# Issuing the gathers of the chosen rows inside the selection's program, and taking the rows half by half

## The chip, the cores and the metric

One core of one Trainium2 chip. The metric is the device time of one execution in microseconds; times given for a kernel are medians of several executions.

## The reference, cut to what matters

The input is 2048 rows of 512 numbers (float32). Four layers follow each other, each adding its result to its input: a gated linear attention; a mixture of 16 experts, two for each row; a linear attention with 16 heads; and a layer that touches only chosen rows. Of that last layer, in short:

```
h      = layernorm(x)                        # of all 2048 rows
score  = h @ w_router
idx    = sort(top_k(score, 256))             # the 256 chosen rows
sel    = h[idx]
q,k,v  = rmsnorm(sel) @ wq + bq, ... wk + bk, ... wv + bv
q,k    = rope(q, idx), rope(k, idx)
x1     = sel + softmax(causal(q k^T)) v @ wo
mlp    = silu(rmsnorm(x1) @ w_gate) * (rmsnorm(x1) @ w_up) @ w_down
out    = x + h, and for chosen rows x[idx] + gate * (x1 + mlp) + (1 - gate) * sel
```

## The kernel before

`linear_attention` (L1503) ends with the selection. Its rows are handled in four blocks of 512. Each block's rows, with their normalised copy, score and inverse root mean square, are stored to DRAM as `rows_kept` (L1580: 2048 rows of 1026 numbers, semaphore `rows_stored`); the sum of both is stored to the output (L1589). Scores are compared with each other to find how many are higher (L1811 on VectorE, L1649 and L1655 on ScalarE, counted by TensorE at L1686). TensorE and VectorE then turn this into the numbers of the 256 chosen rows: 16 one-hot tiles (L1869) multiplied at L1752, copied out at L1873 and L1876, converted to integers in `k.token` at L1879, the last instruction of VectorE's program. POOL (GpSimd) has only the bias sums (L1604) and small powers in this program; SyncE's last duty is the output stores.

`selected_layer` (L1913) is the next program, the last. The 256 chosen rows are two halves of 128 rows (ST = 2), one on each partition.

- POOL (L1987 to L1997) waits for `rows_stored`, then gathers by `k.token`: two indirect DMAs of 128 rows of 4104 bytes from `rows_kept` into `sel` (L1989), both on the semaphore `rows_in`, and two of 128 rows of 1 KB of cosines and sines into `turn` (L1994).
- SyncE (L1969, L1970) loads five small things on one semaphore, `small_in`: ln1, ln2, the q and k biases, and b_v, broadcast over the partitions. Then it feeds the ring of weight chunks (L1978); the first eight chunks of 512 KB have been loaded during the program before.
- VectorE (L2236) waits for both halves, writes `xs`, the rows times their inverse root mean square (L2238, one instruction for each half), then signals once.
- TensorE (L2122) waits for that, transposes `xs` in eight 128x128 pieces (`turn_rows`, L2107) into two banks, each holding two column groups of both halves, then the turns (L2128, four pieces), and waits for `ht_out` before the projections of k (`features`, L2117), and all that follows.
- ScalarE (L2036) waits for both halves, computes the gate's sigmoid, waits for all five small loads (L2038), and copies the two banks scaled by ln1 into `ht` (`spread`, L2018, four instructions), then the turns (L2042).

Of the kernel before, what the change touches and what calls it, by code (L numbers as in the profile page):

```python
# [8 lines left out]
ALU = mybir.AluOpType  # L9
# [6 lines left out]
P = 128  # L16
T = 2048
D = 512
NT = T // P
KT = D // P  # L20
NB = 4
# [8 lines left out]
SEL = 256  # L30
ST = SEL // P
HD = 128
NHQ, NHK = 16, 8
FF = 2048
FFT = FF // P
ROW = 2 * D + 2
# [176 lines left out]
def sems(k, prefix, names):  # L213
    return {n: k.sem(f"{prefix}_{n}") for n in names.split()}
# [1288 lines left out]
def linear_attention(k):  # L1503
# [47 lines left out]
    for n in range(NB):  # L1551
        for i in range(BT):
            tasks.append(("out", n, i))
            if n + 1 < NB and i % 2 == 0:
# [1 line left out]
    ring = Ring(k.sem, "attention", [5, 6, 7], tasks)  # L1556
    s = sems(k, "attention", """router_in rows_in den_out inverse_out out_t kvo_out ln_stats
             ln_rstd rms_out shift_out norm_out score_out diagonal_out broadcast chosen placed place_out onehot_out found
             number_out base_out sign_out bank_read""")
    k.rows_stored = k.sem("rows_stored")  # L1560
    k.chunk_in = [k.sem(f"chunk_in{i}") for i in range(SLOTS)]
    compared_out, counted = ({e: k.sem(f"{what}_{e}") for e in ("dve", "act")} for what in ("compared", "counted"))
# [7 lines left out]
    with nc.Block() as block:  # L1570
# [23 lines left out]
        @block.gpsimd  # L1594
        def _(pool):
            pool.tensor_copy(number, c(k, "number").rearrange("p (a b) -> p a b", b=2)).then_inc(s["number_out"], 1)

            def bases(n):
                for i in range(BT):
                    t = n * BT + i  # L1600
                    pool.wait_ge(s["norm_out"], t + 1)
                    if t >= 2:
                        pool.wait_ge(k.base_in[t % 2], 16 * (t // 2))
                    pool.tensor_tensor(base[:, t % 2, :], rows[:, t, 0:D], rows[:, t, D:2 * D],  # L1604
                                       ALU.add).then_inc(s["base_out"], 1)

            for n in range(NB + 1):
                if n:
                    pool.wait_ge(s["ln_stats"], n)
                    pool_done(pool, pool.tensor_scalar(ve, mv[:, :, 1], 1.0, 1e-5, ALU.mult, ALU.add))  # L1610
                    pool.tensor_tensor(rstd, ve, c(k, "neghalf")[:, 0:BT], ALU.pow).then_inc(s["ln_rstd"], 1)
                    rms = rows[:, (n - 1) * BT:n * BT, 2 * D + 1]
                    pool.wait_ge(s["ln_rstd"], n)
                    pool_done(pool, pool.tensor_tensor(mean_square, mv[:, :, 1], rstd, ALU.mult))
                    pool_done(pool, pool.tensor_tensor(mean_square, mean_square, rstd, ALU.mult))
                    pool_done(pool, pool.tensor_scalar(mean_square, mean_square, 1.0, 1e-6, ALU.mult, ALU.add))
                    pool.tensor_tensor(rms, mean_square, c(k, "neghalf")[:, 0:BT], ALU.pow).then_inc(s["rms_out"], 1)
                if n >= 2:
                    bases(n - 2)
            bases(NB - 1)  # L1620

        @block.scalar
        def _(act):
# [133 lines left out]
        def _(dve):  # L1757
            def done(ins):
                dve_done(dve, ins)
# [116 lines left out]
                ins = dve.scalar_tensor_tensor(found[:, a:a + 1], ps[:, 6 + a, 1:2], float(P), found[:, a:a + 1],  # L1876
                                               ALU.mult, ALU.add)
            done(ins)
            done(dve.tensor_copy(k.token, found))  # L1879

# [21 lines left out]
def hidden_of(sel, j):  # L1904

    return sel[:, j, D:2 * D]
# [6 lines left out]
def selected_layer(k):  # L1913

    nc, io, ps = k.nc, k.io, k.ps
    put = Place(k.arena, 0, k.arena_size)
    sel, xs, ht, kt = put(ST, ROW), put(ST, D), put(KT, SEL), put(NHK, SEL)
    v, b_v, raw, qt = put(ST, NHK * HD), put(NHK * HD), put(2, 2, SEL), put(2, 2, SEL)
    turn, cosine, t1, t2 = put(ST, 2 * P), put(2, SEL), put(2, SEL), put(2, SEL)
    prob, prob_t, attn = [put(2, 3 * P) for _ in range(2)], put(2, 3 * P), put(4, SEL)  # L1920
    silu, hid = put(2, 2, SEL), put(3, 2, SEL)
    x1, x1s, rest, fin, junk = put(ST, D), put(ST, D), put(ST, D), put(ST, D), put(D)
# [25 lines left out]
    for i in range(NHK):  # L1948
        tasks += [("gate", i), ("up", i)]
    ring = Ring(k.sem, "last", [2, 3, 4, 5, 6, 7], tasks)  # L1950
    s = sems(k, "last", """rows_in small_in xs_out ht_out turns_in turn_out raw_out roped
             v_out masked exp_out prob_out pt_out attn_out wo_done x1_out rms2_in rms2_out x1s_out h2_out silu_out
             hid_out down_done fin_out out_stored kt_out gate_out""")
    chunk_in = k.chunk_in
# [3 lines left out]
    def bank(task):  # L1958
        return ps[:, ring.bank(task), :]
# [4 lines left out]
    with nc.Block() as block:  # L1964
# [15 lines left out]
        @block.gpsimd  # L1980
        def _(pool):
            def rsqrt(count, ready, out):
                pool.wait_ge(ready, count)
                pool_done(pool, pool.tensor_scalar(ms, ss, 1.0 / D, 1e-6, ALU.mult, ALU.add))
                pool.tensor_tensor(rstd, ms, c(k, "neghalf")[:, 0:ST], ALU.pow).then_inc(out, 1)

            pool.wait_ge(k.rows_stored, 16 * NB)  # L1987
            for j in range(ST):
                pool.indirect_dma_start(  # L1989
                    out=sel[:, j, :], out_offset=None, in_=k.kept[:, :],  # L1990
                    in_offset=bass.IndirectOffsetOnAxis(ap=token[:, j:j + 1], axis=0), bounds_check=T - 1,
                    oob_is_err=False).then_inc(s["rows_in"], 16)
            for j in range(ST):
                pool.indirect_dma_start(  # L1994
                    out=turn[:, j, :], out_offset=None, in_=io["turns"],
                    in_offset=bass.IndirectOffsetOnAxis(ap=token[:, j:j + 1], axis=0), bounds_check=T - 1,
                    oob_is_err=False).then_inc(s["turns_in"], 16)  # L1997
            rsqrt(1, s["rms2_in"], s["rms2_out"])
            for i in range(2):

                pool.wait_ge(k.base_in[i], 16 * (NT // 2))
            for j in range(ST):
                pool.wait_ge(s["fin_out"], j + 1)
                pool.indirect_dma_start(  # L2004
                    out=io["out"], out_offset=bass.IndirectOffsetOnAxis(ap=token[:, j:j + 1], axis=0),
                    in_=fin[:, j, :], in_offset=None, bounds_check=T - 1,
                    oob_is_err=False).then_inc(s["out_stored"], 16)
            pool.wait_ge(s["out_stored"], 16 * ST)

        @block.scalar  # L2010
        def _(act):
# [21 lines left out]
                act.wait_ge(s["raw_out"], r + 1)  # L2033
                act.sem_inc(ring.empty(task), 1)

            act.wait_ge(s["rows_in"], 16 * ST)  # L2036
            act.activation(gate, sel[:, :, 2 * D], ACT.Sigmoid).then_inc(s["gate_out"], 1)
            act.wait_ge(s["small_in"], 16 * 5)  # L2038
            for a in range(2):
# [54 lines left out]
        def _(pe):  # L2094
# [6 lines left out]
            def turn_rows(name, x):  # L2101
                for a in range(2):
                    ring.free(pe, (name, a))
                    for b in range(2):
                        m = a * 2 + b
                        for j in range(ST):
                            mm = pe.transpose(bank((name, a))[:, b * SEL + j * P:b * SEL + (j + 1) * P],  # L2107
                                              x[:, j, m * P:(m + 1) * P], ident)
                    mm.then_inc(ring.filled, 1)
# [9 lines left out]
                                       start=(j == 0), stop=(j == KT - 1))  # L2119
                mm.then_inc(ring.filled, 1)  # L2120

            pe.wait_ge(s["xs_out"], 1)  # L2122
            turn_rows("xT", xs)
            pe.wait_ge(s["turns_in"], 16 * ST)
            ring.free(pe, ("turnT",))
            for b in range(2):
                for j in range(ST):
# [89 lines left out]
        def _(dve):  # L2217
# [15 lines left out]
                done(dve.tensor_tensor(t2[hi], x[lo], si[lo], ALU.mult))  # L2233
                dve.tensor_tensor(out, t1, t2, ALU.add).then_inc(s["roped"], 1)

            dve.wait_ge(s["rows_in"], 16 * ST)  # L2236
            for j in range(ST):
                ins = dve.tensor_scalar(xs[:, j, :], hidden_of(sel, j), sel[:, j, 2 * D + 1:ROW], None, ALU.mult)  # L2238
            ins.then_inc(s["xs_out"], 1)
            dve.wait_ge(s["gate_out"], 1)  # L2240
            dve.tensor_scalar(left, gate, -1.0, 1.0, ALU.mult, ALU.add)
            dve.wait_ge(s["turn_out"], 1)
# [182 lines left out]
```

## Time and profile before

| | |
|---|---|
| median of 3 runs | 1140.91 us (1139.11 to 1141.25) |
| the profiled execution | 1143.7 us |
| its span | 1141.9 us |
| TensorE busy | 1039.8 us, 91% of the span |
| VectorE, ScalarE, POOL busy | 41%, 23%, 16% |
| mean granted clock of TensorE | 0.952 |
| selection's program ends, last layer's begins | at about 916.5 us |

The span is what the profiler recorded between the first and the last instruction of one execution; the execution's own time is a little longer.
### The profile page before, as it was taken

Reading aid. Unit: us, or ns where it says so; the run is one execution under the profiler, and the core shown is the slowest. Engines: PE = TensorE matmul, PEld = TensorE weight load, DVE = VectorE, ACT = ScalarE, POOL = GpSimd, SP = SyncE. Lnnn points to the kernel's source line nnn. Section 1 sums busy time; section 2 is a strip of 40 time slices with the busy share of each in tenths; the row PEclk is TensorE's granted clock in tenths of the full one; section 3 lists DMA queues with packets and bytes.
Section 4 is the critical chain, followed back from the end, with each engine's and each line's share of the span. In section 5 each row is a group of like instructions: output and inputs, shape, how many; then the busy total and the mean of one; then the engine's idle time right before and its main releaser. Section 6 shows DMA issues by size and latency. Waiting matters only on the chain. (4 is left out here: it accounts for less than half of the span.)

```text
span 1141.9 us, 10813 instructions
## 1 busy us (share of the span) xinstructions
PE 1039.8 (91%) x3920; PEld 608.9 (53%) x3920; DVE 469.5 (41%) x974; ACT 260.4 (23%) x551; POOL 187.4 (16%) x240
## 2 busy tenths in 40 slices
PE   7799899999999999999979999998877369898998
PEld 3444444644466677777534444444323258675775
DVE  5585755574122222211153333113566935772001
ACT  2225233520002121111202111111113422442000
POOL 2202111005500000000035634310023310000000
PEclk9899899999999999999999999998889579998999
DMA  9700000213556667676233202000384534222440
GB/s 356 289 1 0 1 1 0 92 67 131 191 183 205 213 223 227 204 215 205 83 106 106 74 8 67 0 1 28 62 270 111 148 112 141 89 93 74 148 148 18
DMA packets 52997, 133.93 MB, mean 117 GB/s; under 512 B 5280, under 2 KB 21920, under 8 KB 50256
## 3 DMA queue, kind: packets, MB, share of 16 engines
q1 hardware_dynamic: 42784, 106.43, 29.9%
q0 software_dynamic: 5664, 18.35, 4.8%
q10 hardware_dynamic: 4496, 8.46, 1.9%
q8 instruction: 31, 0.51, 0.2%
q14 instruction: 22, 0.18, 0.0%
HBM read 95.20 MB, written 38.29 MB: 117 GB/s over the span
## 5 line engine op out<-in xcount | busy, mean ns | idle before, releaser
L746 PE MATMUL ps<-arena 128*128 128x256 f32 x640 | 142.6, 382 | 2.4 <-PEq L186 2.4
L746 PEld LDWEIGHTS ps<-arena 128*128 128x128 f32 x640 | 122.5, 192 | 26.5 <-issue 10.1
L2117 PE MATMUL ps<-arena,xnt 128*128 128x256 f32 x448 | 102.2, 387 | 4.2 <-DVE arena L2264 2.8
L2117 PEld LDWEIGHTS ps<-arena,xnt 128*128 128x128 f32 x448 | 86.6, 195 | 19.7 <-issue 5.8
L1162 PE MATMUL ps<-arena 128*128 128x512 f32 (+1 forms) x192 | 86.5, 600 | 0.0
L1274 POOL DMA_INDIRECT arena<-expert_out,small x32 | 34.7, 1083 | 274.3 <-DMA expert_out<-arena 265.3
L1720 PE MATMUL ps<-arena 128*128 128x512 f32 x128 | 65.9, 671 | 15.1 <-DVE rows L1765 15.1
L1231 DVE TENSOR_TENSOR arena<-ps,arena 128x256 f32<-128x256 f32 x32 | 13.6, 425 | 141.2 <-ACT arena L1188 141.2
L746 PE MATMUL ps<-xnt,arena 128*128 128x512 f32 x160 | 69.7, 592 | 0.0
L463 PE MATMUL ps<-arena,xnt 128*128 128x512 f32 x128 | 58.3, 600 | 2.1 <-DVE arena L662 1.9
L455 PE MATMUL ps<-arena 128*128 128x512 f32 x128 | 57.3, 596 | 1.0 <-ACT arena L384 1.0
L1403 PE MATMUL ps<-arena,rows 128*128 128x512 f32 x128 | 57.4, 592 | 0.0
L1162 PEld LDWEIGHTS ps<-arena 128*128 128x128 f32 (+1 forms) x192 | 35.2, 189 | 41.5 <-issue 41.5
L1432 PE MATMUL ps<-xnt,arena 128*128 128x512 f32 x128 | 56.9, 592 | 0.0
L1426 PE MATMUL ps<-arena,xnt 128*128 128x512 f32 x128 | 55.8, 594 | 0.0
L1720 PEld LDWEIGHTS ps<-arena 128*128 128x128 f32 x128 | 26.8, 217 | 53.1 <-issue 32.0
L1467 DVE TENSOR_TENSOR arena<-ps,arena 128x512 f32<-128x512 f32 x16 | 11.1, 692 | 95.3 <-PE ps L1432 95.1
L746 PEld LDWEIGHTS ps<-xnt,arena 128*128 128x128 f32 x160 | 30.3, 190 | 37.4 <-issue 37.3
L818 PE MATMUL ps<-arena 128*128 128x512 f32 (+1 forms) x96 | 43.4, 601 | 2.6 <-DVE arena L860 2.6
L463 PEld LDWEIGHTS ps<-arena,xnt 128*128 128x128 f32 x128 | 23.5, 190 | 35.9 <-issue 28.9
L970 POOL DMA_INDIRECT expert_in<-rows,small x32 | 31.4, 981 | 57.6 <-DVEq L1020 48.2
L1432 PEld LDWEIGHTS ps<-xnt,arena 128*128 128x128 f32 x128 | 24.3, 190 | 30.6 <-issue 30.6
(317 smaller groups left out, 1408.6 us busy)
## 6 DMA issues: line engine op xcount, KB each, us to landing
xnt<-in_chunks_dram SPq DMA_DIRECT2D x48, 512.0 KB, 3.4
arena<-in_w_expert_dram SPq DMA_DIRECT2D x16, 1408.0 KB, 6.2
arena<-in_w_expert_dram SPq DMA_DIRECT2D x16, 768.0 KB, 5.2
rows_kept<-rows SPq DMA_DIRECT2D x4, 2052.0 KB, 12.0
expert_in<-arena SPq DMA_DIRECT2D x1, 8192.0 KB, 33.9
arena<-expert_in SPq DMA_DIRECT2D x64, 128.0 KB, 6.4
expert_out<-arena ACTq DMA_DIRECT2D x16, 512.0 KB, 6.5
out_dram<-arena SPq DMA_DIRECT2D x16, 256.0 KB, 2.0
```

The costliest lines, as they stand in the source:

```text
L455: mm = pe.matmul(ps[:, i, :], ot[:, i % 2, j, :], w_og[:, j, :], start=False, stop=(j == KT - 1))
L463: pe.matmul(ps[:, i, :], xnt[n % 2][:, j, i * P:(i + 1) * P], w_ig[:, j, :], start=(j == 0), stop=False)
L746: mm = pe.matmul(out, w[:, j, lo:lo + P], x[:, j, :], start=(j == 0), stop=(j == KT - 1))
L818: mm = pe.matmul(k.ps[:, outer.bank(("down", n, i)), :], k.h_shared[n % 2][0:FROWS[m], m, i * P:(i + 1) * P], down[0:FROWS[m], m, :], star ...
L970: pool.indirect_dma_start(out=k.expert_in[:, :], out_offset=bass.IndirectOffsetOnAxis(ap=k.give[slot][:, t:t + 1], axis=0), in_=rows[:, t, ...
L1162: mm = pe.matmul(ps[:, down_bank[a], :], k.he[p][0:FROWS[m], m, a * P:(a + 1) * P], w[0:FROWS[m], m, :], start=(m == 0), stop=(m == FM - 1))
L1274: pool.indirect_dma_start(out=k.taken[q % 8], out_offset=None, in_=k.expert_out[:, :], in_offset=bass.IndirectOffsetOnAxis(ap=k.take[slot] ...
L1403: mm = pe.matmul(ps[:, j, :], rows[:, t, D + j * P:D + (j + 1) * P], kt[:, t % 2, :], start=(t == 0), stop=(t == NT - 1), skip_group_check ...
L1426: mm = pe.matmul(bank(("Q", n, m)), w_q[:, j, m * P:(m + 1) * P], xnt[n % 2][:, j, :], start=(j == 0), stop=(j == KT - 1))
L1432: mm = pe.matmul(bank(("K", n, i)), xnt[n % 2][:, j, i * P:(i + 1) * P], w_k[:, j, :], start=(j == 0), stop=(j == KT - 1))
L1720: mm = pe.matmul(bank(("out", n, i)), out_t[n % 2][:, m, i * P:(i + 1) * P], kvo[:, m, :], start=(m == 0), stop=(m == KT - 1))
L2117: mm = pe.matmul(bank((what, i))[:, hh * SEL:(hh + 1) * SEL], chunk(what, i)[:, j, hh * P:(hh + 1) * P], ht[:, j, :], start=(j == 0), stop ...
```

## The change

The four gathers are taken out of POOL's stream in the last layer's program and put at the end of POOL's stream in the selection's program. There they wait for the stored rows and for a new semaphore, `token_out`, which the conversion at L1879 raises. The two gathers of rows have a semaphore each (`k.chosen_in[0]`, `[1]`); the two of turns share one. `sel` and `turn` now lie together at the start of the arena, where the program of the selection held its queries (`k.qt`), read last by L1779. VectorE multiplies and signals each half on its own; TensorE transposes half 0 into both banks, then half 1. ScalarE waits for both halves as before. The semaphores live as long as both programs.

```
--- before.py
+++ after.py
@@ -1556,7 +1556,11 @@
     ring = Ring(k.sem, "attention", [5, 6, 7], tasks)
     s = sems(k, "attention", """router_in rows_in den_out inverse_out out_t kvo_out ln_stats
              ln_rstd rms_out shift_out norm_out score_out diagonal_out broadcast chosen placed place_out onehot_out found
-             number_out base_out sign_out bank_read""")
+             number_out base_out sign_out bank_read token_out""")
+    k.chosen_in = [k.sem(f"chosen_in{j}") for j in range(ST)]
+    k.turns_in = k.sem("turns_in")
+    chosen_rows = Place(k.arena, 0, KT * T)
+    sel, turn = chosen_rows(ST, ROW), chosen_rows(ST, 2 * P)
     k.rows_stored = k.sem("rows_stored")
     k.chunk_in = [k.sem(f"chunk_in{i}") for i in range(SLOTS)]
     compared_out, counted = ({e: k.sem(f"{what}_{e}") for e in ("dve", "act")} for what in ("compared", "counted"))
@@ -1618,6 +1622,19 @@
                 if n >= 2:
                     bases(n - 2)
             bases(NB - 1)
+
+            pool.wait_ge(k.rows_stored, 16 * NB)
+            pool.wait_ge(s["token_out"], 1)
+            for j in range(ST):
+                pool.indirect_dma_start(
+                    out=sel[:, j, :], out_offset=None, in_=k.kept[:, :],
+                    in_offset=bass.IndirectOffsetOnAxis(ap=k.token[:, j:j + 1], axis=0), bounds_check=T - 1,
+                    oob_is_err=False).then_inc(k.chosen_in[j], 16)
+            for j in range(ST):
+                pool.indirect_dma_start(
+                    out=turn[:, j, :], out_offset=None, in_=io["turns"],
+                    in_offset=bass.IndirectOffsetOnAxis(ap=k.token[:, j:j + 1], axis=0), bounds_check=T - 1,
+                    oob_is_err=False).then_inc(k.turns_in, 16)
 
         @block.scalar
         def _(act):
@@ -1876,7 +1893,7 @@
                 ins = dve.scalar_tensor_tensor(found[:, a:a + 1], ps[:, 6 + a, 1:2], float(P), found[:, a:a + 1],
                                                ALU.mult, ALU.add)
             done(ins)
-            done(dve.tensor_copy(k.token, found))
+            dve.tensor_copy(k.token, found).then_inc(s["token_out"], 1)
 
 
 
@@ -1914,9 +1931,10 @@
 
     nc, io, ps = k.nc, k.io, k.ps
     put = Place(k.arena, 0, k.arena_size)
-    sel, xs, ht, kt = put(ST, ROW), put(ST, D), put(KT, SEL), put(NHK, SEL)
+    sel, turn = put(ST, ROW), put(ST, 2 * P)
+    xs, ht, kt = put(ST, D), put(KT, SEL), put(NHK, SEL)
     v, b_v, raw, qt = put(ST, NHK * HD), put(NHK * HD), put(2, 2, SEL), put(2, 2, SEL)
-    turn, cosine, t1, t2 = put(ST, 2 * P), put(2, SEL), put(2, SEL), put(2, SEL)
+    cosine, t1, t2 = put(2, SEL), put(2, SEL), put(2, SEL)
     prob, prob_t, attn = [put(2, 3 * P) for _ in range(2)], put(2, 3 * P), put(4, SEL)
     silu, hid = put(2, 2, SEL), put(3, 2, SEL)
     x1, x1s, rest, fin, junk = put(ST, D), put(ST, D), put(ST, D), put(ST, D), put(D)
@@ -1948,7 +1966,7 @@
     for i in range(NHK):
         tasks += [("gate", i), ("up", i)]
     ring = Ring(k.sem, "last", [2, 3, 4, 5, 6, 7], tasks)
-    s = sems(k, "last", """rows_in small_in xs_out ht_out turns_in turn_out raw_out roped
+    s = sems(k, "last", """small_in xs_out ht_out turn_out raw_out roped
              v_out masked exp_out prob_out pt_out attn_out wo_done x1_out rms2_in rms2_out x1s_out h2_out silu_out
              hid_out down_done fin_out out_stored kt_out gate_out""")
     chunk_in = k.chunk_in
@@ -1984,17 +2002,6 @@
                 pool_done(pool, pool.tensor_scalar(ms, ss, 1.0 / D, 1e-6, ALU.mult, ALU.add))
                 pool.tensor_tensor(rstd, ms, c(k, "neghalf")[:, 0:ST], ALU.pow).then_inc(out, 1)
 
-            pool.wait_ge(k.rows_stored, 16 * NB)
-            for j in range(ST):
-                pool.indirect_dma_start(
-                    out=sel[:, j, :], out_offset=None, in_=k.kept[:, :],
-                    in_offset=bass.IndirectOffsetOnAxis(ap=token[:, j:j + 1], axis=0), bounds_check=T - 1,
-                    oob_is_err=False).then_inc(s["rows_in"], 16)
-            for j in range(ST):
-                pool.indirect_dma_start(
-                    out=turn[:, j, :], out_offset=None, in_=io["turns"],
-                    in_offset=bass.IndirectOffsetOnAxis(ap=token[:, j:j + 1], axis=0), bounds_check=T - 1,
-                    oob_is_err=False).then_inc(s["turns_in"], 16)
             rsqrt(1, s["rms2_in"], s["rms2_out"])
             for i in range(2):
 
@@ -2033,7 +2040,8 @@
                 act.wait_ge(s["raw_out"], r + 1)
                 act.sem_inc(ring.empty(task), 1)
 
-            act.wait_ge(s["rows_in"], 16 * ST)
+            for j in range(ST):
+                act.wait_ge(k.chosen_in[j], 16)
             act.activation(gate, sel[:, :, 2 * D], ACT.Sigmoid).then_inc(s["gate_out"], 1)
             act.wait_ge(s["small_in"], 16 * 5)
             for a in range(2):
@@ -2119,9 +2127,18 @@
                                        start=(j == 0), stop=(j == KT - 1))
                 mm.then_inc(ring.filled, 1)
 
-            pe.wait_ge(s["xs_out"], 1)
-            turn_rows("xT", xs)
-            pe.wait_ge(s["turns_in"], 16 * ST)
+            for a in range(2):
+                ring.free(pe, ("xT", a))
+            for j in range(ST):
+                pe.wait_ge(s["xs_out"], j + 1)
+                for a in range(2):
+                    for b in range(2):
+                        m = a * 2 + b
+                        mm = pe.transpose(bank(("xT", a))[:, b * SEL + j * P:b * SEL + (j + 1) * P],
+                                          xs[:, j, m * P:(m + 1) * P], ident)
+                    if j == ST - 1:
+                        mm.then_inc(ring.filled, 1)
+            pe.wait_ge(k.turns_in, 16 * ST)
             ring.free(pe, ("turnT",))
             for b in range(2):
                 for j in range(ST):
@@ -2233,10 +2250,10 @@
                 done(dve.tensor_tensor(t2[hi], x[lo], si[lo], ALU.mult))
                 dve.tensor_tensor(out, t1, t2, ALU.add).then_inc(s["roped"], 1)
 
-            dve.wait_ge(s["rows_in"], 16 * ST)
             for j in range(ST):
-                ins = dve.tensor_scalar(xs[:, j, :], hidden_of(sel, j), sel[:, j, 2 * D + 1:ROW], None, ALU.mult)
-            ins.then_inc(s["xs_out"], 1)
+                dve.wait_ge(k.chosen_in[j], 16)
+                dve.tensor_scalar(xs[:, j, :], hidden_of(sel, j), sel[:, j, 2 * D + 1:ROW], None,
+                                  ALU.mult).then_inc(s["xs_out"], 1)
             dve.wait_ge(s["gate_out"], 1)
             dve.tensor_scalar(left, gate, -1.0, 1.0, ALU.mult, ALU.add)
             dve.wait_ge(s["turn_out"], 1)
```

## Rows read from the trace of the kernel before

**Rows 1.** The page, engines: busy us (share of the span), instructions.
```profile
PE 1039.8 (91%) x3920; PEld 608.9 (53%) x3920; DVE 469.5 (41%) x974; ACT 260.4 (23%) x551; POOL 187.4 (16%) x240
```
**Rows 2.** Timeline, 915 to 930 us: start us, us, engine, line, operation [idle before <- releaser].
```profile
915.86 0.17 DVE L1879 CAST small<-small 128x2 uint32<-128x2 f32 x1
...
917.28 1.12 POOL L1989 DMA_INDIRECT arena<-rows_kept,small  x1 [9.09 <-POOLq L1570]
...
918.70 1.00 POOL L1989 DMA_INDIRECT arena<-rows_kept,small  x1 [0.30 <-issue]
...
921.31 1.00 POOL L1994 DMA_INDIRECT arena<-in_turns_dram,small  x1 [0.30 <-issue]
...
925.11 0.88 DVE L2238 TENSOR_SCALAR arena<-arena 128x512 f32<-128x512 f32 x2 [9.08 <-DMA arena<-rows_kept,small]
...
926.04 1.97 PE L2107 MATMUL ps<-con,arena 128*128 128x128 f32 x8 [10.74 <-DVE arena L2238]
927.26 1.80 ACT L2018 ACTIVATE arena<-ps,small 128x256 f32<-128x256 f32 x4 [1.95 <-PE ps L2107]
...
929.11 9.25 PE L2117 MATMUL ps<-arena,xnt 128*128 128x256 f32 x40 [0.24 <-ACT arena L2018]
```
**Rows 3.** Windows: us; busy us of PE, PEld, DVE, ACT, POOL; clock, DMA share, GB/s.
```profile
926.04:929.83 3.79, 3.55 (x14) 3.06 (x15) 0.03 (x1) 2.28 (x5) 0.00 (x0) 0.50 0.00 0
929.83:936.00 6.17, 6.17 (x30) 5.45 (x29) 1.82 (x3) 0.84 (x2) 0.00 (x0) 1.00 0.26 84
1051.15:1056.12 4.97, 4.97 (x12) 3.98 (x13) 0.42 (x1) 1.28 (x1) 0.00 (x0) 0.50 0.01 2
910.00:916.00 6.00, 3.37 (x32) 2.11 (x32) 5.49 (x25) 0.00 (x0) 0.00 (x0) 0.50 0.00 0
```
**Rows 4.** Timeline of the same stretch, SyncE's issues.
```profile
916.53 0.81 SPq L1969 DMA_DIRECT2D small<-in_ln_dram  x2
...
918.34 0.43 SPq L1970 DMA_DIRECT2D arena<-in_bv_dram  x1
```
**Rows 5.** DMA to landing: of L1989, L1994, L1970, then L1978 in 936 to 945 us.
```profile
DMA to landing us min/median/max: 4.9/5.6/6.4
...
DMA to landing us min/median/max: 4.4/4.7/5.0
...
DMA to landing us min/median/max: 5.2/5.2/5.2
...
DMA to landing us min/median/max: 3.4/3.4/3.5
```
**Rows 6.** Lines L1570 and L1989 (end of the selection's program, first gathers), sequencer entries.
```profile
L1570 POOLq EVENT_SEMAPHORE  x2: 17/17/17, 916.3 to 916.4; - x2
...
L1570 POOLq DRAIN  x1: 1364/1364/1364, 906.9 to 906.9; - x1
...
L1570 DVEq DRAIN  x1: 10/10/10, 916.3 to 916.3; - x1
L1570 SPq EVENT_SEMAPHORE  x1: 17/17/17, 916.5 to 916.5; - x1
...
L1989 POOLq MOVE  x2: 29/29/29, 916.5 to 917.0; - x2
```
**Rows 7.** POOL's last addition, POOL's last scatter, and the DRAIN at the kernel's end.
```profile
906.93 1.26 POOL L1604 TENSOR_TENSOR arena<-rows 128x512 f32<-128x512 f32 x1 [0.36 <-DMA out_dram<-arena]
...
1138.20 0.99 POOL L2004 DMA_INDIRECT out_dram<-arena,small  x1 [0.52 <-issue]
...
L1964 POOLq DRAIN  x1: 537/537/537, 1141.1 to 1141.1; - x1
```
**Rows 8.** End of the routing program: POOL's DRAIN, its last scatter, the scatters' landing.
```profile
L901 POOLq DRAIN  x1: 18271/18271/18271, 291.1 to 291.1; - x1
...
305.47 0.98 POOL L970 DMA_INDIRECT expert_in<-rows,small  x1 [0.30 <-issue]
...
DMA to landing us min/median/max: 2.6/2.7/2.7
```

## The prediction

> **What bounds the kernel now.** I read the page's table of engines first: TensorE is busy for 91% of the span [rows 1], so what moves the end is what leaves TensorE without work. The timeline around the step that the change touches comes next. The selection ends with VectorE's conversion of the token numbers, 915.86 to 916.03 us; TensorE starts the last layer's transposes at 926.04 and its first projection at 929.11 [rows 2]. These 13 us are one chain: end of the selection's program, gathers, normalise, transpose, scaled copies on ScalarE, projection. Behind it TensorE is full (6.17 of 6.17 us in the stretch from 929.83 [rows 3]). A shift of the first projection is therefore a shift of the end, and that instant, 929.11, is what I forecast.
>
> Two conditions stand ahead of the scaled copies, which began at 927.26 [rows 2]: the transposes, and the small loads. SyncE issues those five loads from 916.53 on, the last of them (the bias b_v, 512 KB) at 918.34 [rows 4], and it lands 5.2 us later [rows 5], at 923.5. Today it has 3.7 us to spare. It is the one to watch.
>
> Gathers moved ahead of the program's end. Their first instruction on POOL stands at 916.5 now [rows 6]; with a semaphore of its own it follows the conversion's end, 916.03. Between two engines such a handover took 0.05 us (VectorE's two products run from 925.11 for 0.88, TensorE starts at 926.04) [rows 2]; I take 916.1, so all four gathers come 0.4 us earlier. The wait on the stored rows costs nothing: in 910 to 916 us no DMA moves anything [rows 3], the stores have landed. Nothing of POOL's own stands behind the gathers but the DRAIN. The waits for the rows in the last layer ask for the same data as before.
>
> POOL's time. The four gathers are written one after the other from 917.28 to 921.31 + 1.00 = 922.3 [rows 2]; 0.4 earlier, they end at 921.9. Then the DRAIN. No row shows one right after a gather from DRAM to this place, so I bound it. After POOL's last addition in the same program (906.93 + 1.26 = 908.19) the DRAIN ends at 906.9 + 1.36 = 908.26, 0.1 us behind [rows 6, 7]. After the 32 scatters of the routing program (last one 305.47 + 0.98 = 306.45) it ends at 291.1 + 18.27 = 309.4, so 2.9 us behind [rows 8]. And at the kernel's end, where the second scatter's row ends at 1138.20 + 0.99 = 1139.2, a DRAIN that starts at 1141.1 still lasts 0.54, to 1141.6: 2.4 us behind, with nothing else left on POOL [rows 7]. I take 2.9, the row of the same order of things (indirect DMAs, then DRAIN), with 0.1 and, if it waits for the landings, more (a rival below) as ends. POOL is free at 924.8.
>
> Here the Trainium skill speaks for the short end: Perfetto Trace Analysis, "DMA Instruction — SWDGE (GPSIMD)", says that a POOL-issued DMA's interval ends when the last DSP has written the last descriptor, so nothing would be left for the DRAIN but the finish of the instruction. By that rule the program would end some 2.8 us sooner and the sum would be near the first rival's. The routing program's DRAIN, 2.9 us behind its last scatter [rows 8], doesn't agree.
>
> Barrier. From POOL's events at 916.3 to SyncE's first DMA at 916.53 is 0.2 us [rows 4, 6]: the last layer's program starts at 925.0 instead of 916.5, 8.5 us later.
>
> Cover that goes: the small loads. SyncE needs 916.53 to 918.34, 1.8 us, to reach b_v [rows 4]: issued at 926.8. Its landing took 5.2 us beside the gathers. A chunk load of the same 512 KB with little beside it took 3.4 to 3.5 [rows 5]. In the new place the gathers' data are through, so I take 3.5, with 5.2 as the other end: b_v lands at 930.3. The scaled copies begin then, not at 927.26: **+3.0 us**. Their length and the step to the projection (1.85 us, 927.26 to 929.11) stay.
>
> What runs beside this and costs nothing as long as b_v is that late: the halves. Gather 1 of the chosen rows takes 4.9 us to land, gather 2 takes 6.4 and so lands at 925.1 [rows 2, 5]; moved, and without b_v on the DMA engines, the second is down by 923 to 924.7, before VectorE enters at 925.0. So both halves are there, products run 925.05 to 925.9, the transposes with those of the turns end about 928.6 (2.8 us of TensorE work in the window from 926.04 [rows 3], and 0.1 less where it starts on half a product). The half-by-half order and the semaphore for each half have nothing to gain. If b_v were in time, they would: half 1's four transposes (of eight in 1.97 us [rows 2]) move ahead of half 2's landing, about 1 us.
>
> The clock. TensorE entered the transposes at the lower of its two levels (1.2 GHz, 0.50 in the rows) and rose to the upper (2.4 GHz, 1.00) at 929.83 after 3.8 us with hardly a gap, only 0.7 us into the projections [rows 3]. Changed, it works 3 us, then stands for 3.5 us (928.6 to 932.1). Then the projections start at the lower level again. How long is bounded by that 0.7 us and by the stretch after the attention, where 4.97 us of projections ran at the lower level after a stand [rows 3]. Half the time at the lower level is lost: (4.97 - 0.72) / 2 = 2.1 at most, 0 at least. I take **+1.6 us**, near the stretch that, like this one, comes after a stand.
>
> Sum: 3.0 + 1.6 = +4.6 us. The profiled execution took 1143.7 us with a span of 1141.9; it would become 1148.3. The median of the runs, 1140.91, is 2.8 below that execution, and I carry the difference over: **1145.5 us**. A change of less than 0.2%, 2.3 us, can't be told from none here.
>
> **The rivals.**
>
> Short drain (not slower): POOL's DRAIN ends 0.1 us after the last gather's row, as after the addition [rows 6, 7]. The program starts at 922.2, b_v is issued at 924.0 and lands at 927.4: the scaled copies move by +0.2, with 0 to 1.6 for the clock, since TensorE's stand is shorter. 1141.1 to 1142.7; I put 1141.3. The point from which it decides: the program's start at 924.2 or before, b_v landing by 929.5, keeps the loss under 2.3 us if the clock holds. Both scatter rows speak against it.
>
> Kept clock: as forecast, but TensorE's 3 us of transposes lift the clock before or during the stand. +3.0, 1143.9. The rise at 929.83 after 3.8 us of work speaks for it, the stand against.
>
> Drain until landing (slower still): POOL is held until the last turns row is in SBUF. The turns took 4.4 to 5.0 us from issue, here from 920.9: 925.3 to 925.9, and up to 1.2 for the rest, since the routing's last scatter landed at 305.47 + 2.7 = 308.2 and the DRAIN ended at 309.4 [rows 5, 8]. Program start near 926.6, +1.6 on the forecast: 1147.1; with b_v at 5.2 us as well, 1148.8.
>
> The change as it reads: POOL's DRAIN doesn't hold the others. Then the loads stay where they were, gather 2 lands 0.4 earlier, and half 1's transposes go ahead: -1.4 us, 1139.5. Against it stands that DRAIN of 18 us during which the scatters were written [rows 8].
>
> **How the numbers follow.** Forecast with the clock paid 0.57, kept clock 0.13, until landing 0.08, short drain 0.16, as it reads 0.06. Slower by over 2.3 us: most of the first, two thirds of the second, all of the third, a little of the short drain: 0.70. Within: 0.26. Faster needs more than the change as it reads gives, so only that case with a lucky clock: 0.04. The range leaves out the case as it reads at the low end and the slow landing with full clock cost at the high end: 1141.0 to 1148.6. Cases of both signs do not balance here, so no second range.
>
> **What would show it.** In the changed profile: POOL's first gather row near 916.9; POOL's DRAIN at the selection's closing line ending near 924.8 and the other engines' events just behind it; the first small load near 925.0 and b_v near 926.8; VectorE's products both at once near 925.1; ScalarE's scaled copies waiting for a DMA, not for TensorE; the first projection near 932.1 with a clock of 0.50 for some us. Wrong would be: events at 916.5 (the DRAIN holds nobody), a DRAIN that ends by 922, copies that start with the transposes, or a gap between selection and first projection under 13 us.

## The result, and the profile after

The changed kernel takes 1146.43 us (median of 8 runs, 1142.69 to 1150.08) against 1140.54 for before on the same chip (8 runs, 1139.11 to 1141.33): ratio 1.0053, 95% interval 1.0037 to 1.0068, so 4 to 8 us slower. The forecast was 1145.5, in a range of 1141.0 to 1148.6. The profiled execution took 1147.3 us (before: 1143.7), its span is 1145.5.

First the sequencer entries of the line that closes the selection's program, now L1574 (name, count, ns, first to last start), which answer to [rows 6]:

```profile
L1574 POOLq EVENT_SEMAPHORE  x2: 17/17/17, 922.0 to 922.0; - x2
...
L1574 POOLq DRAIN  x1: 6387/6387/6387, 915.5 to 915.5; - x1
L1574 SPq EVENT_SEMAPHORE  x1: 17/17/17, 922.1 to 922.1; - x1
```

POOL's DRAIN is no longer done before VectorE's; it lasts 6.4 us, to 921.9, and the other engines follow at 922.1. The timeline from the conversion to the first projection answers to [rows 2, 4]:

```profile
913.06 0.17 DVE L1896 CAST small<-small 128x2 uint32<-128x2 f32 x1
914.10 1.12 POOL L1629 DMA_INDIRECT arena<-rows_kept,small  x1 [8.51 <-DVE small L1896]
...
918.13 1.00 POOL L1634 DMA_INDIRECT arena<-in_turns_dram,small  x1 [0.30 <-issue]
922.15 0.81 SPq L1987 DMA_DIRECT2D small<-in_ln_dram  x2
922.20 0.88 DVE L2255 TENSOR_SCALAR arena<-arena 128x512 f32<-128x512 f32 x2 [8.97 <-PEq L1574]
...
922.74 1.97 PE L2137 MATMUL ps<-con,arena 128*128 128x128 f32 x8 [10.23 <-DVE arena L2255]
...
923.96 0.43 SPq L1988 DMA_DIRECT2D arena<-in_bv_dram  x1
...
927.70 1.80 ACT L2025 ACTIVATE arena<-ps,small 128x256 f32<-128x256 f32 x4 [3.99 <-DMA arena<-in_bv_dram]
...
929.55 8.62 PE L2125 MATMUL ps<-arena,xnt 128*128 128x256 f32 x29 [3.99 <-ACT arena L2025]
```

Read the brackets. VectorE no longer waits for a DMA but for the end of the program; both halves are there, and its two products run as one piece of 0.88 us. The copies on ScalarE wait 4 us for b_v, where before they waited for the transposes. From issue to landing b_v took (L1988)

```profile
DMA to landing us min/median/max: 3.7/3.7/3.7
```

and 923.96 + 3.7 = 927.7, where the copies start. From the conversion's end to the first projection it is 929.55 - 913.23 = 16.32 us, against 929.11 - 916.03 = 13.08 in [rows 2]: **+3.24 us**. (The conversion itself comes 2.8 us earlier in this execution than in that of before; no instruction ahead of it differs in work, and over the executions shown below it ends anywhere from 908.9 to 916.6.)

The windows show what the clock did behind that (columns as in [rows 3]):

```profile
929.55:933.79 4.24, 4.24 (x10) 3.43 (x11) 0.00 (x0) 0.60 (x1) 0.00 (x0) 0.50 0.02 4
933.79:984.98 51.19, 47.25 (x231) 41.40 (x231) 33.66 (x69) 12.94 (x36) 0.00 (x0) 1.00 0.38 123
984.98:988.40 3.42, 3.42 (x10) 2.70 (x9) 2.42 (x10) 2.85 (x11) 0.00 (x0) 0.50 0.00 0
```

The projections run 4.24 us at the lower level, where before it was 0.72: (4.24 - 0.72) / 2 = 1.8 us lost. And the clock falls once more for 3.42 us in the attention, 1.7 us lost, where the trace of before shows 1.00 throughout that stretch. This fall begins at 984.98, 0.9 us behind a stand of TensorE ahead of projections. The same stand is there in the trace of before, ahead of its projections at 981.92, and there the clock stays up (first line before, second line changed; what TensorE waited for, us in total, times, longest):

```profile
PE ps L2117 <- DVE arena L2264: 2.8, 1, 2.8
```

```profile
PE ps L2125 <- DVE arena L2281: 2.8, 1, 2.8
```

The sum 3.24 + 1.8 + 1.7 - 2.8 is 3.9, and the spans differ by 3.6.

### The profile page after: what moved, and what is told of

Read it like the earlier page. It is cut to its first block and busy times, and to the rows that moved or that the text cites. A ratio compares the mean times of both kernels' runs of the same rounds, so it can differ in the third digit from the quotient of the medians.

```text
span 1145.5 us, 10814 instructions
## 1 busy us (share of the span) xinstructions
PE 1040.1 (91%) x3920; PEld 609.4 (53%) x3920; DVE 469.6 (41%) x974; ACT 260.5 (23%) x551; POOL 188.1 (16%) x240
## 5 line engine op out<-in xcount | busy, mean ns | idle before, releaser
L2125 PE MATMUL ps<-arena,xnt 128*128 128x256 f32 x448 | 105.7, 396 | 8.0 <-ACT arena L2025 5.3
L2125 PEld LDWEIGHTS ps<-arena,xnt 128*128 128x128 f32 x448 | 89.0, 200 | 24.6 <-ACT arena L2025 6.1
L746 PEld LDWEIGHTS ps<-xnt,arena 128*128 128x128 f32 x160 | 30.3, 190 | 37.4 <-issue 37.3
L463 PEld LDWEIGHTS ps<-arena,xnt 128*128 128x128 f32 x128 | 23.5, 190 | 35.9 <-issue 28.9
L1426 PEld LDWEIGHTS ps<-arena,xnt 128*128 128x128 f32 x128 | 24.6, 193 | 30.5 <-issue 30.5
```

Of the source, the lines that this page charges most:

```text
L463: pe.matmul(ps[:, i, :], xnt[n % 2][:, j, i * P:(i + 1) * P], w_ig[:, j, :], start=(j == 0), stop=False)
L746: mm = pe.matmul(out, w[:, j, lo:lo + P], x[:, j, :], start=(j == 0), stop=(j == KT - 1))
L1426: mm = pe.matmul(bank(("Q", n, m)), w_q[:, j, m * P:(m + 1) * P], xnt[n % 2][:, j, :], start=(j == 0), stop=(j == KT - 1))
L2125: mm = pe.matmul(bank((what, i))[:, hh * SEL:(hh + 1) * SEL], chunk(what, i)[:, j, hh * P:(hh + 1) * P], ht[:, j, :], start=(j == 0), stop ...
```

## The experiments

For each kernel with a profile I give two things of its profiled execution: the start of the first projection behind the conversion's end, and the rest of the span behind the first projection. The first is 13.08 us before and 16.32 changed, the second 212.8 and 216.0. The conversion's own time, which scatters, is in neither. Medians are set against runs of before on the same chip: 1139.52 us (29 runs) for b_v apart, small loads early, rows last and halves alone; 1140.79 (28 runs) for turns back, halves undone and the kernel with six products; 1140.09 (33 runs) for the others. A ratio is not quite the quotient of the two medians; they differ by up to 0.0011.

**b_v apart.** Is it b_v, or the late program as such?

```
-sp.dma_start(b_v, ...).then_inc(s["small_in"], 16)
+sp.dma_start(b_v, ...).then_inc(s["bias_in"], 16)
-act.wait_ge(s["small_in"], 16 * 5)      # ScalarE
+act.wait_ge(s["small_in"], 16 * 4)
-dve.wait_ge(s["small_in"], 16 * 5)      # VectorE
+dve.wait_ge(s["bias_in"], 16)
```

> The changed kernel with one edit: the bias b_v gets a semaphore of its own, which only VectorE waits for; ScalarE's scaled copies wait for the four small loads alone. Late-loads theory: the copies start when the fourth small load is down, about 1.7 us after its issue, so some 2.3 us sooner than in the changed kernel; TensorE stands 2 us instead of 4 and part of the clock loss goes too. Median about 3 us under the changed kernel, so 1143 to 1144. Rival (the late start of the program on VectorE and TensorE is what costs, not b_v): the first projection moves by less than 0.5 us and the median stays near 1146.

Measured: 1141.89, ratio 1.0016 (1.0003 to 1.0029). First projection at 13.67, 2.65 us earlier than changed, and TensorE stands 1.45 us ahead of it instead of 3.99. b_v was the last wait; without it more than half of the loss goes. The loss by the clock does not go with it, as I had expected in part: its mean over the first 10 us of projections is 0.81 against 0.79.

**Small loads early.** All five go out at the end of SyncE's part of the selection's program, into the arena behind `turn`.

```
+sp.wait_ge(s["out_t"], NB * KT)
+for to, what in small_loads: sp.dma_start(to, io[what]).then_inc(k.small_in, 16)
+sp.dma_start(b_v, ...).then_inc(k.small_in, 16)
```

> The changed kernel with the five small loads (ln1, ln2, both head biases, b_v) issued by SyncE at the end of the selection's program, into the arena beside the chosen rows. Late-loads theory: everything that the copies need is there when the last layer's program starts, 8.9 us behind the conversion of the token numbers; transposes from 9.5 us, copies from about 11.0, first projection 12.9 us behind the conversion, against 16.3 in the changed kernel and 13.1 before; the clock as before. Median 1140 to 1141, equal to before. Rival (POOL's DRAIN alone costs): the median stays over 1143.

Measured: 1142.44, ratio 1.0019 (1.0004 to 1.0033). First projection at 12.58, earlier than expected and 0.5 us earlier than before, yet the median is above before. The rest of the span is 216.0 instead of 212.8, and here is the first part of it:

```profile
924.59 19.65 PE L2129 MATMUL ps<-arena,xnt 128*128 128x256 f32 x80 [0.66 <-ACT arena L2029]
```

```profile
924.59:928.90 4.31, 4.31 (x10) 3.51 (x11) 0.00 (x0) 0.60 (x1) 0.00 (x0) 0.50 0.01 4
```

TensorE stood only 0.66 us ahead of the projections and still ran 4.31 us of them at the lower level; before, it stood 0.24 us and ran 0.72. So late loads explain the first number and not the whole time; this was the first sign that the clock weighs more than I had given it, and that the length of the stand doesn't tell its price.

**Rows last.** What does POOL's DRAIN wait for?

```
 (the two loops of indirect_dma_start change places: turn first, then sel)
```

> The changed kernel with the order of POOL's four gathers turned round: the two of 1 KB turns first, the two of 4104-byte rows last. It tells two theories of POOL's DRAIN apart. Fixed tail: the DRAIN ends 2.4 to 2.9 us behind the last gather's row (2.8 in the changed kernel), whatever it moves. Until landing: the last gather now lands about 5 us from its issue instead of 3.6 to 3.9, so the DRAIN ends 4 us or more behind its row, and the program starts 1.3 us later.

Measured: one execution, 1145.91. POOL's timeline and the DRAIN:

```profile
916.03 1.00 POOL L1634 DMA_INDIRECT arena<-rows_kept,small  x1 [0.30 <-issue]
```

```profile
L1574 POOLq DRAIN  x1: 8141/8141/8141, 913.4 to 913.4; - x1
```

```profile
DMA to landing us min/median/max: 4.2/4.8/5.3
```

The last gather's row ends at 917.0, the DRAIN at 913.4 + 8.1 = 921.5, 4.5 us behind; the slower row gather landed 5.3 us behind its issue, and 916.03 + 5.3 is 921.3. The fixed tail is refuted, the wait for the landing fits.

**Turns back.** The same question from the other side: the two gathers of turns return to the head of the last layer's program.

```
 (ahead of POOL's DRAIN only the gathers into sel; those into turn before rsqrt in selected_layer)
```

> The changed kernel with the two gathers of turns put back at the head of the last layer's program; only the gathers of rows stay ahead of POOL's DRAIN. Until landing: the second row gather is issued 2.3 us behind the conversion and lands 5.4 later, so the DRAIN ends near 7.9 and the program starts near 8.1 (8.9 in the changed kernel), first projection near 15.6. Fixed tail of 2.8 us: the DRAIN ends near 6.1, the program starts near 6.3, first projection near 13.8.

```profile
912.96 1.00 POOL L1629 DMA_INDIRECT arena<-rows_kept,small  x1 [0.30 <-issue]
```

```profile
L1574 POOLq DRAIN  x1: 6406/6406/6406, 911.8 to 911.8; - x1
```

```profile
DMA to landing us min/median/max: 4.3/4.7/5.2
```

The DRAIN ends at 918.2, and 912.96 + 5.2 is 918.2. In the changed kernel the turns landed (L1634)

```profile
DMA to landing us min/median/max: 3.6/3.8/3.9
```

behind their issue, so the last of them, at 918.13, gives 921.7 to 922.0 against a DRAIN to 921.9. In all three orders the DRAIN ends within 0.2 us of the last landing. (The routing program's DRAIN is not covered by that: it ended 1.2 us behind its last scatter's landing, 309.4 against 308.2 in [rows 8], and why stays open.) First projection at 15.26, as the landing theory had it. The median, 1147.01, ratio 1.0053 (1.0031 to 1.0076), doesn't show the 1 us gained.

**Halves undone** in the changed kernel: TensorE waits for both products.

```
-pe.wait_ge(s["xs_out"], j + 1)
+pe.wait_ge(s["xs_out"], ST)
```

> The changed kernel with half of the change undone: TensorE waits for both halves of the normalised rows before its first transpose (in the changed kernel's trace both products run back to back anyway, since both halves land before the program starts). Theory: halves bring nothing once the program starts this late; first projection at 16.3 us behind the conversion as in the changed kernel, within 0.3, and the median 3 to 6.5 us above before. Rival (the halves still hide something): first projection 0.5 us or more later than in the changed kernel.

Measured: 1145.16, ratio 1.0032 (1.0012 to 1.0052). First projection at 15.76; its DRAIN ended 0.4 us sooner, by the turns' landing. Nothing is lost without the halves; the intervals overlap, so no gain is shown either.

**Halves alone**, on the kernel before.

```
 (gathers and small loads where they were; k.chosen_in[j], xs_out for each half, half-by-half transposes as in the change)
```

> The kernel before with only the second part of the change: gathers and small loads stay in the last layer's program, each half of the rows has its own semaphore, VectorE and TensorE take it half by half. Expected: half 1's product and four transposes run before half 2 lands; copies start about 1.1 us behind the second landing instead of 2.2, first projection near 12.1 us behind the conversion instead of 13.1. Median 1139.0 to 1140.0, at most 0.1% faster than before. Rival (halves bring nothing, as the second bank's end decides): first projection unchanged, median 1140.5.

Measured: 1143.44, ratio 1.0023 (1.0010 to 1.0035), slower, with the first projection at 12.33, 0.75 us earlier. ScalarE's timeline and the windows show what stands against that (the first line is from the trace of before, the others are this kernel's):

```profile
916.53 1.28 ACT L2037 ACT_TABLE_LOAD   x1 [11.26 <-PEq L1570]
```

```profile
925.65 1.28 ACT L2043 ACT_TABLE_LOAD   x1 [20.87 <-DMA arena<-rows_kept,small]
926.94 0.20 ACT L2043 ACTIVATE small<-arena 128x2 f32<-128x2 f32 x1
927.05 1.78 ACT L2023 ACTIVATE arena<-ps,small 128x256 f32<-128x256 f32 x4
```

```profile
928.88:932.68 3.80, 3.80 (x9) 3.05 (x10) 0.00 (x0) 0.60 (x1) 0.00 (x0) 0.50 0.02 4
```

With one wait ahead of the sigmoid its table load ran in the shadow of the gathers; with two it starts only once both halves have landed, at 925.65. And the transposes, now in two pieces with a stand of 2.2 us between, leave 3.80 us of projections at the lower level. The table load cost little: the copies start 1.44 us behind the start of the second product (925.61), and 1.32 us behind it in the run below that loads the table early (924.47, 925.79). The loss is behind the first projection, where the rest of the span is 216.0 instead of 212.8. Expecting a gain I had priced neither.

**Filler.** The changed kernel, with work in TensorE's stand.

```
+for _ in range(4):
+    pe.matmul(ps[:, 0, :], ident, k.rows[:, 0, 0:D], start=True, stop=True)
 pe.wait_ge(s["ht_out"], 2)
```

> The changed kernel with four more matrix products of 128x512 on TensorE between the turns' transposes and the wait for the scaled copies; their result, in a bank that the next use overwrites, is read by nobody. They fill the stand of 4 us. Clock theory: the first projection stays 16.3 us behind the conversion, but the clock has risen by then or within 1 us (4.3 us at the lower level in the changed kernel), and the later fall of 3.4 us in the attention goes as well. Median 1.8 to 3.5 us below the changed kernel's 1146.4, that is 2.5 to 4.5 us above before. Rival (the clock is chance, not the stand): nothing gained, the ratio to before stays at 1.005.

```profile
927.70:931.70 4.00, 4.00 (x20) 3.54 (x20) 0.00 (x0) 0.90 (x2) 0.00 (x0) 1.00 0.00 0
```

Measured: 1144.58, ratio 1.0033 (1.0011 to 1.0055). First projection at 16.15, now at the upper level from the start; rest 213.3 instead of 216.0. So the clock term is real, and filling the stand took it away. That is not to say that its length sets the price: 0.66 us of it cost as much with small loads early. The second fall did not go, contrary to the expectation. The interval overlaps with that of the changed kernel, so the gain stands on the trace.

**Warm before.** The kernel before with twelve such products at the head of the last layer.

> The kernel before with twelve more matrix products of 128x512 on TensorE at the head of the last layer's program, while it waits for the rows; the result is read by nobody. Clock theory: transposes at the upper level (eight in 1.35 us instead of 1.97) and no projection at the lower one, so the copies come 0.5 us sooner and 0.4 to 1.8 us of clock loss go: median 1 to 2.3 us below before. Rival (clock of no weight here): same as before within 0.5 us.

Measured: 1143.80, ratio 1.0021 (1.0003 to 1.0038), slower. The products were mis-sized: they run 12.03 us, to 1.5 us beyond the end of the rows' products on VectorE, and push the first projection to 14.97. Clock 1.00 over the first 10 us behind it, later fall as in changed. A test of the clock spoilt by its own tool.

**Early loads, halves, early table**, with the gathers left in place.

```
+act.activation(junk[:, 0:ST], c(k, "ones")[:, 0:ST], ACT.Sigmoid)   # ahead of ScalarE's waits
 (small loads as in small loads early; halves as in halves alone)
```

> Gathers stay in the last layer's program, the five small loads go out at the end of the selection's program, rows taken half by half, and ScalarE computes one sigmoid of a constant ahead of its waits, so that its table is loaded before the rows come (in the run with the halves alone the load of 1.28 us stood between the second landing and the copies). Expected: the second half of rows lands 7.5 to 8 us behind the conversion instead of 9.06, first projection at 11.2 instead of 13.1. The spread transposes let the clock rise later, which gives 1 to 2 us back: median 0 to 1.5 us below before. Rival (clock loss outweighs): 1 us or more above before, as with the halves alone.

Measured: 1141.02, ratio 1.0001 (0.9984 to 1.0018). First projection at 11.48, 1.6 us earlier than before, and no gain: 2.9 us are lost behind it by the clock (0.71 over its first 10 us of projections). With ten products of warm-up in addition:

> As the kernel with early small loads, halves and early table, and ten more matrix products of 128x512 on TensorE at the head of the last layer's program, whose result is read by nobody. Both gains and no clock loss: first projection near 11.0 us behind the conversion at the upper level, median 2.5 to 4 us below before. If the products end too late (10 at the lower level are 8.5 us), the transposes of half 1 wait for them, and the first projection comes near 11.5.

Measured: 1139.09, ratio 0.9995 (0.9976 to 1.0014). Ten are too many again (they run 10.40 us where I had allowed 8.5, the transposes are held back to 10.8, first projection 13.54). With six:

> As the kernel with gathers in place, early small loads, halves, early table and products at the head of the last layer, with six of those products instead of ten. Ten took until 10.8 us behind the conversion and held the transposes back by some 2 us. Six end by 8.5 at the latest, so the first projection comes at 11.0 to 11.5 instead of 13.5, with the clock up. Median 2 to 3.5 us below before. Rival (the stand between six products and the rows lets the clock fall or not rise): first projection as early, but 3 us or more of projections at the lower level, median no better than before.

Measured: 1138.11, ratio **0.9971** (0.9952 to 0.9989), the only kernel faster than before with its interval clear of 1, if narrowly. First projection at 11.24. In its profiled execution the clock was up through the transposes and fell just as the projections began:

```profile
909.50:920.12 10.62, 8.86 (x24) 4.24 (x24) 1.05 (x3) 3.25 (x7) 4.12 (x4) 0.81 0.40 125
920.12:924.00 3.88, 3.88 (x10) 3.14 (x11) 0.00 (x0) 0.60 (x1) 0.00 (x0) 0.56 0.00 0
```

so a part of the warm-up's worth was lost here. This execution took 1137.66, near the median of the 12, but what made it short lies ahead of the edited stretch: its conversion ended at 908.9 against 916.0 in the trace of before, and from there to the end it took 227.0 us against 225.9. The trace therefore doesn't show where the gain of the median comes from, and that the products cause it is not shown.

**The account over all of them.** Clock is the mean in the first 10 us of projections; "later fall" is a mean of 0.96 in the stretch 40 to 80 us behind the first projection; both lose (1 - clock) times the length. Times in us.

| kernel | first projection | clock, first 10 | later fall | lost by both | rest of span |
|---|---|---|---|---|---|
| before | 13.1 | 0.96 | no | 0.4 | 212.8 |
| changed | 16.3 | 0.79 | yes | 3.7 | 216.0 |
| b_v apart | 13.7 | 0.81 | yes | 3.5 | 215.6 |
| small loads early | 12.6 | 0.78 | yes | 3.8 | 216.0 |
| rows last | 18.1 | 0.70 | no | 3.0 | 214.9 |
| turns back | 15.3 | 0.85 | yes | 3.1 | 215.4 |
| halves undone | 15.8 | 0.71 | no | 2.9 | 214.8 |
| halves alone | 12.3 | 0.81 | yes | 3.5 | 216.0 |
| filler | 16.2 | 1.00 | yes | 1.6 | 213.3 |
| warm before | 15.0 | 1.00 | yes | 1.6 | 214.2 |
| early loads, halves, table | 11.5 | 0.71 | no | 2.9 | 215.1 |
| the same, ten products | 13.5 | 1.00 | no | 0.0 | 212.5 |
| the same, six products | 11.2 | 0.83 | yes | 3.3 | 215.8 |

The last two columns go together: take one from the other and 211.7 to 212.6 remain in every row. So the differences behind the first projection are the clock's. First projection and rest together are 225.9 before and 232.3 changed; what a kernel has above 225.9 agrees to within 1.5 us with what its time has above the median of before. The exception is the kernel with six products, which is 1.2 us longer by the traces and 2.7 us shorter by the medians. These are single executions; the medians carry the scatter of the clock, which is why two kernels 1 us apart in the first column can't be told apart by time.

## Why the prediction came out right

By its steps. Gathers earlier by 0.4: the first gather's row stands 0.87 us behind the conversion, 1.25 before. DRAIN's end at 8.8 behind the conversion: 8.7. Program start 9.0: 8.9. b_v issued 10.8: 10.7. b_v's landing 3.5: 3.7. Copies 14.3: 14.5. So +3.0 was +3.2. Both halves there on entry, nothing for the halves to gain: so it is, and the run with the halves undone says the same. Clock +1.6: +1.8 by 4.24 us at the lower level.

Three steps were not right or not there. **The DRAIN** I held to be a fixed tail of 2.9 us behind the last gather's row, and gave its waiting for the landing 8 in 100. The two orders of gathers show that it waits for the landing. The size fitted because the last gather is one of the small ones: with b_v out of the way it landed in 3.6 to 3.9 us, of which 1.0 is its own row, and 2.8 remain. That the size came out was luck. The rival that had the mechanism right priced it with the turns' landings of before (4.4 to 5.0, [rows 5]) and another 1.2, and was too slow by 1.6 us for that. The Trainium skill, Perfetto Trace Analysis, "DMA Instruction — SWDGE (GPSIMD)", counts the gather's interval to the last descriptor only; that agrees with the rows here (1.0 us, landing 2.6 us after its end), but the short DRAIN that I drew from it is refuted by 6.39 us of DRAIN. The same skill's PSUM — Partial Sum Buffer, "Engine vs sequencer instructions", has the drain wait for "the engine to go fully idle"; in these traces idle includes the gathers in flight.

**The later fall of the clock**, 1.7 us in the attention, was not in the sum. It is in the profiled executions of eight of the thirteen rows above and not in that of before. The run with the filler, where the stand before the first projections is gone and the fall remains, speaks against that stand as its cause. In the changed kernel it comes just behind the stand of 2.8 us in the attention, but the kernels without the fall have that stand too. What decides it stays open: one trace for each kernel doesn't tell whether before has it as often. With it, the median's 5.9 us against 4.6 forecast would be accounted for (3.2 + 1.8 + a part of 1.7), but that split of the median is argued, not shown. An estimate from the mean granted clock of every run points the same way. One minus that mean, times the span, is 54.8 us over the 8 runs of changed (mean 0.952) and 49.9 to 51.1 over the three sets of before (0.955 to 0.956). Of the difference, 1.6 is TensorE's longer idle time at 0.50 (half of 3.2), which costs nothing; 2 to 3 us are left for the clock.

**What the clock goes by** I had put down to TensorE's stand ahead of the projections. Filling the stand removed the loss, but 0.66 us of stand with small loads early cost as much as 3.99 us in changed (4.31 and 4.24 us at the lower level), so +1.6 against +1.8 is a near hit on a size whose cause I had only in part.

The profiled execution was forecast at 1148.3 and took 1147.3. Two things that were in no step partly cancel there: the conversion came 2.8 us earlier than in the trace of before, and the later fall cost 1.7.

The rivals: short drain is refuted, kept clock too (4.24 us at the lower level). The change as it reads I had forecast 1.4 us faster. What stood in its way is the one barrier; no run has it without, so that gain is not shown.

## What to carry to other kernels

A gather put ahead of a program's end is not free of that program: here the end waited until it had landed, and every engine waited with it, also the one that had other loads to issue. Look at what was issued in the shadow of the thing you move (here small loads with 3.7 us to spare), and send that ahead first. When a wait in front of dense matrix work is shortened or cut in pieces, look at what TensorE does just before that work, and at the granted clock behind it: in the traces here the clock cost as much as the waits and took back what three edits had won by a shorter chain. The one kernel that came out faster had part of TensorE's idle time filled with products, though its trace doesn't show them to be the reason.

## What was not expected of the hardware

Two waits ahead of an activation instead of one moved its table load, 1.28 us, from the shadow of the gathers (at 916.53 before) to behind the second half's landing (925.65); 0.1 us of it showed in the start of the copies. And one 128x512 product of float32 shows as two entries: twelve give 24, in 12.03 us.
